# GpSimd scales two columns of each layer between its gathers, VectorE takes back features in steps 6 and 7, and the end is reordered

**Profiler page.** How to read it: one execution, slowest core, us unless ns; L and a number is a source line. 1 busy time by engine, 2 the same in 40 slices (tenths; PEclk the granted TensorE clock), 3 DMA queues, 4 the chain that set the end, 5 groups by cost and what they waited for, 6 DMA issues and landing times.

```text
span 301.8 us, 5742 instructions
## 1 busy us (share of the span) xinstructions
PE 238.8 (79%) x2127; PEld 111.3 (37%) x2127; DVE 279.2 (93%) x170; ACT 239.2 (79%) x728; POOL 249.1 (83%) x191
## 2 busy tenths in 40 slices
PE   0548987698877798787888798698997798899776
PEld 0422333332332235332463245322462145433664
DVE  0599999979999999999999999999899999999990
ACT  1323526249996989989999989988899989998994
POOL 6777789889888988889888898889889899994750
PEclk9999999889979999999999999997999999999999
DMA  3533331222132112322132112321222110000000
GB/s 87 168 105 106 104 91 37 73 75 66 35 90 70 55 37 70 90 57 68 54 89 70 45 45 73 88 55 53 72 72 71 55 51 2 2 2 2 1 2 1
DMA packets 9309, 18.02 MB, mean 60 GB/s; under 512 B 4553, under 2 KB 5121, under 8 KB 9282
## 3 DMA queue, kind: packets, MB, share of 16 engines
q0 software_dynamic: 6144, 16.79, 19.4%
q1 hardware_dynamic: 3138, 0.87, 1.4%
HBM read 17.64 MB, written 0.00 MB: 58 GB/s over the span
## 4 chain that ended last, share of the span: by engine, by line
ACT 30%; PE 25%; POOL 16%; DVE 13%; issue 12%; DMA 3%; DVEq 0%; ACTq 0%; POOLq 0%
PE acc L873 18%; ACT y L540 13%; POOL rows L355 12%; DVE prod L709 5%; DVE y L751 4%; POOL prod L370 4%; ACT xt L464 4%; DVE prod L712 3%; ACT relu L483 3%; ACT prod L540 3%; DMA rows<-in_tbl,idx 3%; PE x_ps L847 2%; ACT diag L473 2%; ACT y L527 2%; ACT hid L554 1%
## 5 line engine op out<-in xcount | busy, mean ns | idle before, releaser
L709 DVE TENSOR_TENSOR prod<-xt,x_ps 128x1024 f32<-128x1024 f32 (+11 forms) x48 | 157.3, 3324 | 1.9 <-ACT xt L464 1.9
L355 POOL DMA_INDIRECT rows<-in_tbl,idx x128 | 123.0, 961 | 33.9 <-issue 30.9
L873 PE MATMUL acc<-prod,w 128*32 128x512 f32 x896 | 112.5, 620 | 30.1 <-ACT relu L483 10.8
L540 ACT ACTIVATE y<-y,bias_all 128x256 f32<-128x256 f32 x210 | 103.7, 502 | 1.2 <-DVE y L751 1.2
L847 PE MATMUL x_ps<-ident,rows 128*128 128x128 f32 x256 | 43.3, 303 | 19.8 <-DMA rows<-in_tbl,idx 17.5
L873 PEld LDWEIGHTS acc<-prod,w 128*32 128x32 f32 x896 | 27.8, 111 | 83.1 <-issue 72.7
L464 ACT COPY xt<-x_ps 128x512 f32<-128x512 f32 x64 | 36.6, 584 | 27.3 <-PE x_ps L847 27.3
L751 DVE TENSOR_TENSOR y<-p_ps,h 128x1792 f32<-128x1792 f32 (+2 forms) x27 | 52.1, 1931 | 4.0 <-ACT y L540 2.2
L712 DVE TENSOR_TENSOR prod<-xt,x_ps 128x3072 f32<-128x3072 f32 (+3 forms) x16 | 54.5, 3446 | 0.0
L847 PEld LDWEIGHTS x_ps<-ident,rows 128*128 128x128 f32 x256 | 30.5, 153 | 46.6 <-issue 35.4
L483 ACT ACTIVATE relu<-acc,bias_bank 128x512 f32<-128x512 f32 (+1 forms) x40 | 26.0, 654 | 20.6 <-PE acc L873 20.6
(11 more groups left out here) (84 smaller groups left out, 170.8 us busy)
## 6 DMA issues: line engine op xcount, KB each, us to landing
rows<-in_tbl,idx POOLq DMA_INDIRECT x128, 2.8
w<-in_W_top SPq DMA_DIRECT2D x1, 512.0 KB
idx<-in_ids SPq DMA_DIRECT2D x8, 8.0 KB, 1.8
w<-in_W_top SPq DMA_DIRECT2D x1, 128.0 KB
h<-in_dense_ctx SPq DMA_DIRECT2D x8, 8.0 KB, 1.7
w_rows<-in_L_rec_Ws SPq DMA_DIRECT2D x1, 48.0 KB
bias_all<-in_L_rec_bs SPq DMA_DIRECT2D x1, 24.0 KB
vec_rows<-in_b_top SPq DMA_DIRECT2D x1, 2.0 KB
```

The source lines that it names most:

```text
L355: pool.indirect_dma_start(out=rows[:, f, :], out_offset=None, in_=tables[f], in_offset=bass.IndirectOffsetOnAxis(ap=idx[:, parity, f:f + 1 ...
L540: last = act.activation(y_o, y_o, ACT.Relu, bias=bias_all[:, o:o + 1], accum_out=h[:, parity, o:o + 1])
L709: dve.tensor_tensor(out_, a, b, ALU.mult).then_inc(dve_mult, 1)
L873: last = pe.matmul(acc[ACC_OF_BANK[k]][32 * c:32 * c + 32, 0:cols], weights[:, half, :], groups[c][:, :, half * P:(half + 1) * P], start=( ...
```

**Timings so far.**

| what | before |
|---|---|
| median of 3 runs | 302.5 us (302.03 to 302.8) |
| time of the profiled execution | 303.63 us |
| span of the profiled execution | 301.8 us |
| mean granted TensorE clock | 0.983 |
| busy: TensorE, VectorE, ScalarE, GpSimd | 238.8, 279.2, 239.2, 249.1 us |
| GpSimd gathers (L355) | 128, mean 961 ns |
| GpSimd odd products of 2048 elements (L382) | 8, mean 4596 ns |
| GpSimd select of 128 elements (L349) | 1, 285 ns |
| ScalarE columns of 256 elements (L527) | 36, mean 525 ns |
| VectorE waits for ScalarE outputs y, xt and h | 2.2, 1.9 and 1.6 us |

**Computes.**

```python
# 1024 samples, 16 features, 256 elements each, gathered from 16 tables; Ws[i] is (16, 256)
e = stack([tbl_f[ids[:, f]] for f in range(16)], axis=1)          # (1024, 16, 256)
xk = e
for i in range(3):
    z = einsum('bfe,bge->bfge', e, xk).reshape(B, F * F, E)       # all products of features
    z = swapaxes(z, 1, 2)                                         # (B, E, 256)
    z = relu(einsum('bcl,oc->bol', z, Ws[i]) + bs[i][None, :, None])
    z = sum(z, axis=-1)                                           # (B, 16)
    outs.append(z)
    xk = broadcast_to(z[:, :, None], (B, F, E))
h = concatenate(outs + [dense_ctx], axis=1)
h = relu(h @ W_top1 + b_top1)
h = relu(h @ W_top2 + b_top2)
y = h @ W_top3
```

**Change tried.**

`DVE_Z` falls from 14 and 12 columns to 12 and 9, for layers 1 and 2. GpSimd makes the next two columns of each layer with one scalar multiply each, placed behind the gathers of features 10 and 11 (layer 1 of the tile before) and of 2 and 3 (layer 2 of the tile before that). ScalarE keeps two columns in layer 1 and has five instead of four in layer 2. In steps 6 and 7 GpSimd has one old feature where it had up to two, and VectorE has the others. In `finish`, ScalarE sums one output of tile 6 that VectorE summed, layer 2 of tile 6 is scaled in two pieces, and the order of some short operations and of TensorE's fillers is changed.

```diff
--- before.py
+++ after.py
@@ -53,8 +53,8 @@
 
 
 POOL_G_FIRST = [0] * STEPS
-POOL_G = [[0, 0, 1, 1, 1, 1, 2, 2], [0, 0, 1, 1, 1, 1, 2, 1]]
-POOL_G_SECOND = [0, 0, 1, 1, 1, 1, 1, 2]
+POOL_G = [[0, 0, 1, 1, 1, 1, 1, 1], [0, 0, 1, 1, 1, 1, 1, 1]]
+POOL_G_SECOND = [0, 0, 1, 1, 1, 1, 1, 1]
 POOL_G_LAST = [0, 1, 2, 3, 3, 3, 3, 3]
 
 GATHERED_AT = [[], [], [0], [1, 2], [3], [4], [5], [6]]
@@ -73,12 +73,17 @@
 
 
 SHARED = 6
+SUMMED = 1
 POOL_PIECE = F // 4
 
 SPLIT = 3
 
 
-DVE_Z = [14, 12]
+DVE_Z = [12, 9]
+
+
+POOL_Z = 2
+COLUMN_BEHIND = [(10, 11), (2, 3)]
 
 
 def pool_features(t, parity):
@@ -193,6 +198,7 @@
         p_copied = sem("p_copied")
         y_ready = sem("y_ready")
         y_pooled = sem("y_pooled")
+        column_scaled = [sem(f"column_scaled{layer}") for layer in (1, 2)]
         y_summed = sem("y_summed")
         y_scaled = sem("y_scaled")
         y_shared = sem("y_shared")
@@ -227,17 +233,20 @@
         def scaled(t, layer, half, i):
 
 
-            if is_last(t):
-                return 4 * t - 1 + 2 * (layer - 1) + (2 if i >= F // 4 else 1)
+            if pooled(t, layer):
+                return 4 * t + 2 * (layer - 1) + (2 if i >= F // 4 else 1)
             return 4 * t + 2 * (layer - 1) + half + 1
 
         def sums_done(t, layer):
 
 
 
-            if is_last(t):
-                return 4 * t + layer - 1
-            return 4 * t + 2 * layer - (1 if pooled(t, layer) else 0)
+            return 4 * t + (layer if is_last(t) else 2 * layer)
+
+        def pieces_pooled(t, layer, i):
+
+
+            return F // 2 // POOL_PIECE * (2 * late_count(t) + layer - 2) + i // POOL_PIECE + 1
 
         def pooled(t, layer):
 
@@ -349,13 +358,32 @@
             pool.affine_select(out=ident[:, :], in_=ident[:, :], compare_op=ALU.not_equal, fill=1.0,
                                base=0, pattern=[[-1, P]], channel_multiplier=1).then_inc(ident_ready, 1)
 
+            def gather_row(parity, f):
+
+                pool.indirect_dma_start(
+                    out=rows[:, f, :], out_offset=None, in_=tables[f],
+                    in_offset=bass.IndirectOffsetOnAxis(ap=idx[:, parity, f:f + 1], axis=0),
+                ).then_inc(rows_landed[f // 2], 16)
+
             def gather(parity, j):
 
                 for f in (2 * j, 2 * j + 1):
-                    pool.indirect_dma_start(
-                        out=rows[:, f, :], out_offset=None, in_=tables[f],
-                        in_offset=bass.IndirectOffsetOnAxis(ap=idx[:, parity, f:f + 1], axis=0),
-                    ).then_inc(rows_landed[j], 16)
+                    gather_row(parity, f)
+
+            def scale_column(t, parity, layer, i):
+
+                pool.wait_ge(p_copied, t + 1)
+                if layer == 1:
+
+                    pool.wait_ge(z0_ready, t + 1)
+                    need(pool, y_summed, 4 * t)
+                else:
+
+                    pool.wait_ge(y_summed, sums_done(t, 1))
+                g = DVE_Z[layer - 1] + i
+                z = (layer - 1) * F + g
+                pool.tensor_scalar(y[:, :, :, g, :].rearrange("p h o f -> p (h o) f"), p_sb[:, layer - 1, :, :],
+                                   h[:, parity, z:z + 1], None, ALU.mult).then_inc(column_scaled[layer - 1], 1)
 
             def multiply(t, parity, j):
 
@@ -387,7 +415,12 @@
                 if is_first(t):
 
                     pool.wait_ge(turned, g + 1)
-                gather(1 - parity, g)
+                for f in (2 * g, 2 * g + 1):
+                    gather_row(1 - parity, f)
+                    if exists(t - 1) and f in COLUMN_BEHIND[0]:
+                        scale_column(t - 1, 1 - parity, 1, COLUMN_BEHIND[0].index(f))
+                    if exists(t - 2) and f in COLUMN_BEHIND[1]:
+                        scale_column(t - 2, parity, 2, COLUMN_BEHIND[1].index(f))
 
             def tile(t, parity):
                 for j in range(STEPS):
@@ -399,6 +432,9 @@
                     if exists(t + 1):
                         for g in GATHERED_AT[j]:
                             gather_next(t, parity, g)
+                    elif j == 3:
+                        for i in range(POOL_Z):
+                            scale_column(t - 2, parity, 2, i)
 
                 if not is_first(t):
                     multiply_odd(t, parity)
@@ -522,7 +558,7 @@
                     act.wait_ge(y_summed, 4 * t + 2)
                 a = p_sb[:, layer - 1, :, :]
                 out_ = y[:, :, :, :, :].rearrange("p h o g f -> p (h o) g f")
-                for g in range(DVE_Z[layer - 1], F):
+                for g in range(DVE_Z[layer - 1] + POOL_Z, F):
                     z = (layer - 1) * F + g
                     last = act.activation(out_[:, :, g, :], a, ACT.Copy, scale=h[:, parity, z:z + 1])
                 last.then_inc(y_scaled, 1)
@@ -531,9 +567,12 @@
 
                 if half == 0 and not is_late(t):
                     act.wait_ge(y_scaled, 2 * t + layer)
+                    act.wait_ge(column_scaled[layer - 1], POOL_Z * (t + 1))
                 for i in range(first, end):
 
-                    if i == first or is_last(t) and half == 0 and i == F // 4:
+                    if half == 1 and pooled(t, layer):
+                        act.wait_ge(y_pooled, pieces_pooled(t, layer, i))
+                    elif i == first or pooled(t, layer) and i == F // 4:
                         act.wait_ge(y_ready, scaled(t, layer, half, i))
                     o = layer * F + half * (F // 2) + i
                     y_o = y_of(t, layer)[:, half, i, :, :].rearrange("p g f -> p (g f)")
@@ -642,16 +681,18 @@
                 sum_layer(t - 1, other, 2, 0, end=F // 4, whole=False)
                 copy_p(t)
                 sum_layer(t - 1, other, 2, 0, first=F // 4)
+                sum_layer(t - 1, other, 2, 1, end=SUMMED)
                 sum_layer(t, parity, 1, 0, end=F // 4, whole=False)
                 relu_hid2(t - 2)
                 copy_h(t - 1)
                 sum_layer(t, parity, 1, 0, first=F // 4)
                 relu_hid1(t - 1)
-                sum_layer(t, parity, 2, 0)
+                sum_layer(t, parity, 2, 0, end=F // 4, whole=False)
+                relu_hid2(t - 1)
+                sum_layer(t, parity, 2, 0, first=F // 4)
                 copy_score(t - 2)
-                relu_hid2(t - 1)
+                copy_h(t)
                 copy_score(t - 1)
-                copy_h(t)
                 relu_hid1(t)
                 relu_hid2(t)
                 copy_score(t)
@@ -739,7 +780,7 @@
                     if is_late(t):
 
                         dve.wait_ge(y_shared, 2 * late_count(t) + 1)
-                if is_last(t) and half == 0:
+                if pooled(t, layer) and half == 0:
                     pieces = [(0, F // 4), (F // 4, F // 4)]
                 else:
                     pieces = [(0, F // 2)]
@@ -764,8 +805,7 @@
                 for i in range(first, end):
                     if pooled(t, layer) and (i == first or i % POOL_PIECE == 0):
 
-                        dve.wait_ge(y_pooled, F // 2 // POOL_PIECE * (2 * late_count(t) + layer - 2)
-                                    + i // POOL_PIECE + 1)
+                        dve.wait_ge(y_pooled, pieces_pooled(t, layer, i))
                     o = layer * F + F // 2 + i
                     y_o = y_of(t, layer)[:, 1, i, :, :].rearrange("p g f -> p (g f)")
                     last = dve.scalar_tensor_tensor(out=y_o, in0=y_o, scalar=bias_all[:, o:o + 1],
@@ -807,7 +847,7 @@
                 scale_layer(t - 1, other, 1, 1)
                 share_layer(t - 1, other, 1)
                 scale_layer(t - 1, other, 2, 0)
-                share_layer(t - 1, other, 2, 0, POOL_PIECE)
+                share_layer(t - 1, other, 2, SUMMED, POOL_PIECE)
                 copy_z0_part(t)
                 share_layer(t - 1, other, 2, POOL_PIECE, POOL_PIECE + 2)
                 copy_z0(t, parity)
@@ -922,7 +962,7 @@
 
                 pe.wait_ge(pt_copied, t + 1)
 
-                need(pe, y_ready, 4 * t - 1 if is_last(t) else 4 * t)
+                need(pe, y_ready, 4 * t)
                 by_group = p_ps[:, :, :, :].rearrange("p l o (c i) -> p c (l o) i", i=4)
                 for i in range(4):
                     last = pe.transpose(by_group[:, :, :, i], pt[:, i * P:(i + 1) * P], ident[:, :])
@@ -1058,8 +1098,9 @@
                 top1(t - 1)
                 top3(t - 2)
                 top2(t - 1)
-                keep_busy(5)
+                keep_busy(2)
                 top3(t - 1)
+                keep_busy(2)
                 turn_h(t, parity, t)
                 top1(t)
                 top2(t)
```

**Forecast.** The prediction took VectorE to bound the kernel, with GpSimd and ScalarE capping the gain. It summed 302.5 - 3.2 (VectorE) + 0.6 (ScalarE) - 1.2 (end) = 298.7 us, between 296.6 and 301.4.

**Effect.** Change in run time: +5.4%.

The changed kernel takes 320.12 us (median of 6 runs, 318.17 to 321.09) against 302.65 us before: 1.0535 times as long, 95% interval 1.0497 to 1.0574. It is slower by 17.5 us, where 3.8 us less was forecast.

The account below looks back on a forecast made before the run.

Parts of the forecast that it names:

- VectorE's saving: VectorE's multiplies in tiles 0 to 5 shrink by 8.0 us, nine returned features cost 4.8 us: net 3.2 us less.
- VectorE bounds the kernel: Where the change acts, VectorE's page row is full from the second slice on; its releasers sum to a few microseconds.
- GpSimd hardly waits and caps the gain: GpSimd hardly waits apart from 0.16 to 0.30 us between gathers; ScalarE is nearly full; both cap VectorE's gain.
- GpSimd's price: On GpSimd, 24 columns of 256 elements at 0.4 to 0.5 us, less 0.14 us each, add 6 to 9 us.
- It keeps pace: GpSimd loses 10 us of features and gains 6 to 9 us of columns, so it doesn't fall behind.
- The credit of 0.14 us a column for a shorter gap: Each of GpSimd's 24 new columns was priced 0.14 us lower because a gap gets shorter.
- The way to the other side: Rival: GpSimd columns cost 0.9 us, 18 us against 10; TensorE and ScalarE get data over 1 us later; 304.5 us; slower 0.08.
- ScalarE's fifth column: ScalarE gains one 525 ns column a tile, pitch 0.45 us, and may give back some 0.6 us of the gain.
- The end: At the end, moving the last h copy ahead and starting tile 6's sums after half a multiply brings 1.2 us.

**Why the prediction was wrong.**

**The main cause.** The change is slower because GpSimd, which had no time to spare, was given more work than it gave up. In five tiles of the kernel before (73.2 to 240.7 us) it had no idle time but the fixed gaps of 0.16 to 0.31 us beside its gathers, and its tile took 33.5 us. The change takes nine features from it (1107 ns each, 10.0 us) and adds 24 columns of 256 elements at 939 ns, 22.5 us. That is 12.5 us more work, and 5.1 us of waiting ahead of the columns come on top: together 17.6 us, where the kernel lost 17.5. GpSimd's tile became 36.4 us, and all other engines follow it, since it feeds TensorE with products and ScalarE with columns. With the columns moved to VectorE and everything else kept, the kernel took 303.04 us, ratio 1.0001; with the columns left in place but cut to 16 of their 256 elements, 342 ns each, it took 305.59 us, and with both columns of a layer in one operation of 1047 ns, behind the second of the two gathers, 305.42 us.

**VectorE's saving.** The prediction had VectorE lose 8.0 us of multiplies and take 4.8 us of products, a net of 3.2 us. The sizes were right: the multiplies went from 45.2 to 37.2 us, the smaller layer-2 one taking 1353 ns, as read off the slope. (VectorE's busy time fell by only 2.2 us, from 279.2 to 277.0; it counts the time in which two neighbouring operations overlap once, and the sum of the operations' own durations fell by 3.7 us, from 291.1 to 287.4.) What failed is that the whole net was counted as time. "VectorE bounds the kernel" rested on its row of busy tenths (full from the third slice, not from the second), and VectorE was indeed busy for 168.0 of 170.2 us in five tiles, counted from its products of step 7, the last step of a tile: 34.0 us a tile. But GpSimd was just as full, with a tile of 33.5 us counted from its own odd products (one a tile), and a tile can't get shorter than the longer of the two. The prediction did say that GpSimd hardly waits and caps the gain; the sum has no term for it.

**GpSimd's price, the step that failed.** The prediction put a column at 0.4 to 0.5 us, from a select of 128 elements (285 ns) and a product of 512 (1291 ns), and concluded "It keeps pace". The column took 939 ns. With 16 elements instead of 256 the same operation took 342 ns, so by these two sizes it has about 0.3 us that doesn't depend on its size, and (939 - 342) / 240 = 2.5 ns for each further element (an estimate, as the 16 elements are one run and the 256 are 16 runs apart from each other in the output). The product costs (2398 - 1291) / 512 = 2.2 ns an element: a scalar multiply, with one tensor read instead of two, isn't cheaper per element here. The Trainium skill, in "GPSIMD Engine Reference", section "3.1 Elementwise — side-by-side cycle accounting", gives 4497 ns for a two-tensor operation of 2048 elements on this engine and puts its 2.6 cycles an element down to the two inputs sharing a read port. The trace agrees with the time (4596 ns for the odd product). By that reason alone a one-input operation would be faster an element, and the measured 2.5 ns decides that this one is not. Even a straight line between the prediction's two rows gives 0.62 us at 256 elements, not 0.4 to 0.5; the estimate leaned on the cheapest neighbour, a different operation. The nearest rows by operand, at 512 elements and up, gave 0.18 us plus 2.2 ns an element, 0.74 us, which would already have left no gain: 24 times 0.6 us net of the gap is 14 us against 10. The credit of 0.14 us a column for a shorter gap was close to nothing as well: GpSimd's gaps ahead of gathers fell by 2.2 us in all (33.9 to 31.7), but its gathers took 1.9 us more (123.0 to 124.9).

**The way to the other side.** The prediction named this outcome as its strongest rival, with 0.9 us a column and 304.5 us, and gave slower a chance of 0.08. The price was met almost exactly and the time was out by 16 us. The rival's own numbers, 18 us for 10, are 8 us on an engine that never waits, so 310.5 us; writing 304.5 set the new work partly against slack that wasn't there. Of the 9.6 us from there to the measured 320.1, some 4.5 are the new work being 12.5 us and not 8, and 5.1 the wait of the next point.

**The wait that closes a loop.** The prediction had GpSimd's lateness reach TensorE and ScalarE, but not come back. The first layer-1 column waits until ScalarE has finished the layer-2 sums of the tile before it, which in ScalarE's order stand behind a copy that hangs on a TensorE round, and this round waits for GpSimd's product of step 4. So GpSimd's lateness comes back to it: it stood still 5.1 us in all ahead of columns, up to 2.0 us in a tile. In the two worst tiles TensorE had idled 3.3 us for that product, and its next round took 3.64 us instead of 1.92 at a granted clock of 0.50. The next tile had the same idle time, but the clock rose sooner; there TensorE took 1.4 us less up to ScalarE's copy, and GpSimd waited 0.47 us instead of 1.87. With the layer-1 columns two gathers later the wait was gone, a tile took 35.5 us, and the kernel 316.79 us. Some 4.6 of the 14.5 us lost in five tiles are this wait.

**ScalarE's fifth column.** The prediction gave it back 0.6 us. With four columns on ScalarE, and the tenth on VectorE, the kernel took 318.81 us, 1.3 us less, with runs that overlap those of the changed kernel. The kernel of 303.04 us, without GpSimd's columns, kept five on ScalarE, so the fifth is no part of the main cause; whether it costs half a microsecond or more can't be told from that.

**The end.** The prediction had 1.2 us from an earlier copy of the last h and earlier sums. With the new end alone the kernel took 304.15 us, ratio 1.0023 (0.9991 to 1.0054), so nothing of it shows. The local step did happen: the copy came 0.4 us behind the last sum instead of 1.6. In the changed kernel a step close to the end cost TensorE 1.6 us more: the 16 matmuls of the MLP's second layer, of the last tile but one, took 3.61 us against 2.05 before, as the timelines show,

```profile
306.39 3.61 PE L1016 MATMUL x_ps<-hid,w 128*128 128x128 f32 x16 [1.31 <-ACT hid L593]
```

```profile
289.70 2.05 PE L976 MATMUL x_ps<-hid,w 128*128 128x128 f32 x16 [1.31 <-ACT hid L554]
```

with a granted clock of 0.66 from 305 to 310 us. The wait just before it is 1.31 us in both. What differs is the wait before that one, for ScalarE's copy of h: 1.41 us in the changed kernel and 0.83 us before. It is 1.41 us in all five kernels that have columns on GpSimd, and in each the 16 matmuls took 3.44 to 3.78 us; in the kernel before, with the end alone and with the columns on VectorE it is 0.83, 1.01 and 0.44 us, and they took 2.05. So the slow matmuls go with a longer idle time just before. No run changed that wait alone, so the cause isn't shown, and neither is what they cost the kernel: from GpSimd's last odd product to the end it took 33.4 us, the kernel before 33.3.

**What to carry to other kernels.**

When several engines are equally full, price the change on each of them by its tile period, gaps included, and let the longest decide; a saving on one is worth nothing while another grows. Price an operation that no row shows from rows of the same engine at the nearest size, take the dearest neighbour as a bound, and check whether the sum still holds there. Work put into the fixed order of a busy engine brings its waits along: follow each new wait back, and see whether the engine itself stands at the other end.

**What the runs showed of the hardware.**

- A scalar multiply on GpSimd took 342 ns for 16 elements a partition and 939 ns for 256, its output being 16 runs of 16 elements whose starts lie 256 elements apart. One two-tensor product that makes both columns, 512 elements, took 1047 ns, less than the 1288 ns of a product of features of that size. The operand patterns differ in more than the operation, so which part of it makes the scalar form dear isn't separated.
- The gathers of GpSimd took 976 ns on average in the changed kernel against 961 before, and 1.01 to 1.02 us each where one follows a column.
